# A gated feed-forward turned round: the weights stand in TensorE, 512 tokens pass through

## The edit

Only `phase_ffn` and the order in which the host lays out its weights are changed. Gate and up weights now stand in PE (128 hidden values at a time) while 512 tokens pass through, so `h` comes out with the hidden values on the partitions and the tokens along the row. The host puts the hidden units in such an order that the four members of a selection group lie on one partition in four consecutive blocks of 128; a block of four such units is compared, ranked and selected as a whole with rows of 512 tokens, now contiguous. The kept `hk` is already the stationary operand that the product with `w_down` needs, so the transposes of `hk` and their copies are gone. There are 32 units (4 batches x 8) and 8 blocks; PE does the product with `w_down` two blocks behind, every four units. Gate and up weights come in four transfers, each with a semaphore of its own, and the loops are unrolled instead of run by `Fori`.

```diff
@@ -1849,194 +1849,236 @@
 
 def phase_ffn(nc, st, wgu_in, wd_in, y):
 
-    FQ = FF // 4
+    CH = FF // P
+    MB = CH // 4
+    HB = B * MB
+    UN = HB * 4
+    KB = 3
+    LD = 2
+    WP = FF // 4
     with ExitStack() as ctx:
         sb, ps, sem = opener(nc, ctx, "ff")
...
-        xt = sb("xt", [P, 2, KD, P])
-        sg = sb("sg", [P, 2, 512])
-        h = sb("h", [P, 2, FF])
-        a = sb("a", [P, 2, FF])
-        cm = sb("cm", [P, 2, 3, 2, FQ], BF16)
-        ef = sb("ef", [P, 2, 2, 2, FQ], BF16)
-        sm = sb("sm", [P, 2, 4, FQ], BF16)
-        hk = sb("hk", [P, 2, FF])
-        ht = sb("ht", [P, 2, FF // P, P])
+        xt = sb("xt", [P, 2, KD, L])
+        sg = sb("sg", [P, 2, L])
+        h = sb("h", [P, 2, 4, L])
+        a = sb("a", [P, 2, 4, L])
+        cm = sb("cm", [P, 2, 3, 2, L], BF16)
+        ef = sb("ef", [P, 2, 2, 2, L], BF16)
+        sm = sb("sm", [P, 2, 4, L], BF16)
+        hk = sb("hk", [P, KB, 4, L])
         stats = sb("stats", [P, NT, 6])
-        p_t = ps("p_t", [P, 512])
+        p_t = [ps(f"p_t{i}", [P, 512]) for i in range(2)]
         p_g = [ps(f"p_g{i}", [P, 512]) for i in range(2)]
         p_u = [ps(f"p_u{i}", [P, 512]) for i in range(2)]
-        p_h = [ps(f"p_h{i}", [P, 512]) for i in range(2)]
-        p_y = ps("p_y", [P, 512])
+        p_y = [ps(f"p_y{i}", [P, 2, D]) for i in range(2)]
         block = ctx.enter_context(nc.Block())
 
-        def quads(ap):
-            return ap.rearrange("p (m s) -> p s m", s=4)
+        def tile_after(q):
+
+            b, c = divmod(q, CH)
+            n = (b + 1) * TB + c - (CH - TB)
+            return n if c >= CH - TB and n < NT else None
 
         @block.sync
         def _(sp):
-            sp.dma_start(wgu[:, :, :, :], wgu_in).then_inc(w_ld, 16)
+            for i in range(FF // WP):
+                sp.dma_start(wgu[:, :, :, i * WP:(i + 1) * WP], wgu_in[:, :, :, i * WP:(i + 1) * WP]).then_inc(w_ld[i], 16)
             sp.dma_start(wd[:, :, :], wd_in).then_inc(wd_ld, 16)
-            sp.wait_ge(w_ld, 16)
+            for i in range(FF // WP):
+                sp.wait_ge(w_ld[i], 16)
             sp.wait_ge(wd_ld, 16)
 
         @block.vector
         def _(dve):
             finish_stats(nc, st, None, dve, eps, root, rstd)
 
-            def normalise(n, u):
-                dve.wait_ge(xt_ps, n + 1)
-                dve.tensor_scalar(xn[:, u, :], st.x[:, ds(n, 1), :], st.mv[:, ds(n, 1), 0], st.rstd[:, ds(n, 1)],
+            def normalise(n):
+                if n >= 2:
+                    dve.wait_ge(xt_ps, n - 1)
+                dve.tensor_scalar(xn[:, n % 2, :], st.x[:, n, :], st.mv[:, n, 0:1], st.rstd[:, n:n + 1],
                                   ALU.subtract, ALU.mult).then_inc(xn_ok, 1)
 
-            def gate(n, u):
-                for j in range(2):
-                    dve.wait_ge(sg_ok, 2 * n + j + 1)
-                    dve.wait_ge(u_ps, 2 * n + j + 4)
-                    dve.tensor_tensor(h[:, u, j * 512:(j + 1) * 512], sg[:, j, :], p_u[j][:, :],
-                                      ALU.mult).then_inc(h_ok, 1)
-
-            def compare(n, u):
-                dve.wait_ge(abs_ok, 2 * n + 4)
-                dve.wait_ge(s_ok, 4 * n + 1)
-                v = quads(a[:, u, :])
-                dve.tensor_tensor(cm[:, u, 0], v[:, 0:4:2], v[:, 1:4:2], ALU.is_ge).then_inc(c_ok, 1)
+            def gate(q):
+                i, s = divmod(q, 4)
+                dve.wait_ge(sg_ok, q + 1)
+                dve.wait_ge(u_ps, q + 1)
+                if i >= 2:
+                    dve.wait_ge(abs_ok, q - 7)
+                    dve.wait_ge(k_ok, q - 7)
+                dve.tensor_tensor(h[:, i % 2, s, :], sg[:, q % 2, :], p_u[q % 2][:, :], ALU.mult).then_inc(h_ok, 1)
+
+            def compare(i):
+                u = i % 2
+                dve.wait_ge(abs_ok, 4 * i + 4)
+                if i >= 2:
+                    dve.wait_ge(s_ok, 4 * (i - 1))
+                v = a[:, u]
                 dve.tensor_tensor(cm[:, u, 1], v[:, 0:2], v[:, 2:4], ALU.is_ge).then_inc(c_ok, 1)
                 for s in range(2):
                     dve.tensor_tensor(cm[:, u, 2, s], v[:, s], v[:, 3 - s], ALU.is_ge).then_inc(c_ok, 1)
-
-            def select(n, u):
-                hv, kv = quads(h[:, u, :]), quads(hk[:, u, :])
-                dve.wait_ge(ht_ps, 2 * n + 1)
+                dve.tensor_tensor(cm[:, u, 0], v[:, 0:4:2], v[:, 1:4:2], ALU.is_ge).then_inc(c_ok, 1)
+
+            def select(i):
+                u = i % 2
+                if i >= KB:
+                    dve.wait_ge(y_ps, i - KB + 1)
                 for s, (least, op) in enumerate(((2.0, ALU.is_ge), (1.0, ALU.is_ge), (0.0, ALU.is_ge),
                                                  (1.0, ALU.is_le))):
-                    dve.wait_ge(s_ok, 4 * n + s + 6)
-                    dve.scalar_tensor_tensor(kv[:, s], sm[:, u, s], least, hv[:, s], op, ALU.mult).then_inc(k_ok, 1)
-
-            def take_stats(n, u):
-                dve.wait_ge(y_ok, n + 2)
-                dve.bn_stats(stats[:, ds(n, 1), :].rearrange("p o s -> p (o s)"),
-                             y[:, ds(n, 1), :].rearrange("p o d -> p (o d)")).then_inc(stat, 1)
-
-            pipeline(dve, NT, 2, (0, normalise), (3, compare), (2, gate), (3, select), (5, take_stats))
+                    dve.wait_ge(s_ok, 4 * i + s + 1)
+                    dve.scalar_tensor_tensor(hk[:, i % KB, s], sm[:, u, s], least, h[:, u, s], op,
+                                             ALU.mult).then_inc(k_ok, 1)
+
+            def take_stats(b):
+                for n in range(b * TB, (b + 1) * TB):
+                    dve.wait_ge(y_ok, n // 2 + 1)
+                    dve.bn_stats(stats[:, n, :], y[:, n, :]).then_inc(stat, 1)
+
+            for n in range(TB):
+                normalise(n)
+            for q in range(UN):
+                gate(q)
+                if q % 4 == 0 and q >= 4:
+                    compare(q // 4 - 1)
+                if q % 4 == 3 and q >= 4:
+                    select(q // 4 - 1)
+                if tile_after(q) is not None:
+                    normalise(tile_after(q))
+                if q % CH == CH - 1 and q // CH >= 2:
+                    take_stats(q // CH - 2)
+            compare(HB - 1)
+            select(HB - 1)
+            take_stats(B - 2)
+            take_stats(B - 1)
             dve.wait_ge(stat, NT)
             for n in range(NT):
                 dve.bn_aggr(st.mv[:, n, :], stats[:, n, :]).then_inc(agg, 1)
 
         @block.gpsimd
         def _(pool):
-            pool.sem_inc(k_ok, 5)
-
-            def sums(n, u):
-                c, e = cm[:, u], ef[:, u]
-                pool.wait_ge(c_ok, 4 * n + 9)
-
-                pool.tensor_tensor(e[:, 0], c[:, 1], c[:, 2], ALU.add).then_inc(ef_ok, 1)
-                for s in range(2):
-                    pool.tensor_tensor(e[:, 1, s], c[:, 1, s], c[:, 2, 1 - s], ALU.add).then_inc(ef_ok, 1)
-                pool.wait_ge(ef_ok, 3 * n + 7)
-                pool.wait_ge(k_ok, 4 * n + 1)
-
-
-                pool.tensor_tensor(sm[:, u, 0], c[:, 0, 0], e[:, 0, 0], ALU.add).then_inc(s_ok, 1)
-                pool.tensor_tensor(sm[:, u, 1], e[:, 0, 1], c[:, 0, 0], ALU.subtract).then_inc(s_ok, 1)
-                pool.tensor_tensor(sm[:, u, 2], c[:, 0, 1], e[:, 1, 0], ALU.subtract).then_inc(s_ok, 1)
-                pool.tensor_tensor(sm[:, u, 3], c[:, 0, 1], e[:, 1, 1], ALU.add).then_inc(s_ok, 1)
-
-            pipeline(pool, NT, 2, (3, sums))
+            for i in range(HB):
+                u = i % 2
+                c, e, m = cm[:, u], ef[:, u], sm[:, u]
+                pool.wait_ge(c_ok, 4 * i + 3)
+                if i >= 2:
+                    pool.wait_ge(s_ok, 4 * (i - 1))
+                pool.tensor_tensor(e[:, 0], c[:, 1], c[:, 2], ALU.add).then_inc(e_ok, 1)
+                pool.tensor_tensor(e[:, 1, 0], c[:, 1, 0], c[:, 2, 1], ALU.add).then_inc(e_ok, 1)
+                pool.wait_ge(c_ok, 4 * i + 4)
+                pool.wait_ge(e_ok, 3 * i + 1)
+                if i >= 2:
+                    pool.wait_ge(k_ok, 4 * (i - 1))
+                pool.tensor_tensor(m[:, 0], c[:, 0, 0], e[:, 0, 0], ALU.add).then_inc(s_ok, 1)
+                pool.tensor_tensor(m[:, 1], e[:, 0, 1], c[:, 0, 0], ALU.subtract).then_inc(s_ok, 1)
+                pool.tensor_tensor(e[:, 1, 1], c[:, 1, 1], c[:, 2, 0], ALU.add).then_inc(e_ok, 1)
+                pool.wait_ge(e_ok, 3 * i + 2)
+                pool.tensor_tensor(m[:, 2], c[:, 0, 1], e[:, 1, 0], ALU.subtract).then_inc(s_ok, 1)
+                pool.wait_ge(e_ok, 3 * i + 3)
+                pool.tensor_tensor(m[:, 3], c[:, 0, 1], e[:, 1, 1], ALU.add).then_inc(s_ok, 1)
 
         @block.scalar
         def _(act):
-            act.sem_inc(y_ok, 1)
             finish_stats(nc, st, act, None, eps, root, rstd)
...
-            def take_x(n, u):
-                act.wait_ge(xt_ps, n + 3)
-                act.wait_ge(u_ps, 2 * n + 1)
```

(170 more changed lines are left out.)

## The computation

```python
def _L1_ffn_ref(x, w_gate, w_up, w_down):          # (256,1024) (256,1024) (1024,256)
    def _sparsify_2to4(h):
        B, S, I = h.shape
        g = h.reshape(B, S, I // 4, 4)
        a = jnp.abs(g)
        _, idx = jax.lax.top_k(a, 2)
        pos = jnp.arange(4)
        mask = (pos == idx[..., 0:1]) | (pos == idx[..., 1:2])
        return (g * mask.astype(g.dtype)).reshape(B, S, I)
    h = jax.nn.silu(jnp.einsum('bsh,hi->bsi', x, w_gate)) * jnp.einsum('bsh,hi->bsi', x, w_up)
    h_sparse = _sparsify_2to4(h)
    return jnp.einsum('bsi,ih->bsh', h_sparse, w_down)
...
x = x + _layernorm(_L1_ffn_ref(_layernorm(x, axis=-1), L1_ffn_w_gate, L1_ffn_w_up, L1_ffn_w_down), axis=-1)
```

## The kernel as it stood

| | |
|---|---|
| time, median of 3 runs | 1948.14 us (1941.48 to 1952.88) |
| the profiled execution, its span | 1949.5 us |
| PE busy over the span | 1468.6 us (75%) |
| DVE, ACT, POOL busy over the span | 947.3, 669.6, 634.0 us |
| DMA of the phase's weights issued | at 1719.07 us of the span |
| first matmul of the phase (a transpose of `xn`) | at 1730.33 us |
| last copy of the phase's output out of PSUM | at 1932.20 us |
| from 1760 to 1900 us: PE busy | 140.00 of 140 us, granted clock 1.00 |
| from 1712 to 1722 us, from 1722 to 1740 us: granted clock | 0.50, 0.61 |

### Profiler output for the unedited kernel

One profiled execution on the slowest core, in us unless ns is written; L12 is line 12 of the kernel. 1 busy time (PEld: TensorE's weight loads), 2 busy tenths in 40 slices (PEclk: granted clock), 3 DMA queues, 4 the chain that ended last, 5 costly groups with the idle time before them and its releaser, 6 DMA issues. The chain is left out here.

```text
span 1949.5 us, 52041 instructions
## 1 busy us (share of the span) xinstructions
PE 1468.6 (75%) x16473; PEld 999.9 (51%) x16474; DVE 947.3 (49%) x2823; ACT 669.6 (34%) x1957; POOL 634.0 (33%) x664
## 2 busy tenths in 40 slices
PE   5661137874566398999989809799999999839995
PEld 3351137753322266666667606466665666516663
DVE  3562966567821144444445444344443444346664
ACT  3430014334211133333333313444544454333333
POOL 0000013621277355555556614802103000024443
PEclk9765558986577699999999959899998999969998
DMA  2199920000033388889886530000000000010001
GB/s 70 46 86 52 390 113 1 1 6 2 27 129 126 120 198 203 208 203 211 208 194 109 88 108 1 6 1 1 1 1 3 1 1 1 1 65 0 0 0 43
DMA packets 114521, 147.48 MB, mean 76 GB/s; under 512 B 43008, under 2 KB 94464, under 8 KB 114176
## 3 DMA queue, kind: packets, MB, share of 16 engines
q1 hardware_dynamic: 63600, 89.60, 18.5%
q0 software_dynamic: 27648, 34.21, 10.2%
q10 hardware_dynamic: 23184, 22.57, 4.3%
HBM read 138.87 MB, written 67.24 MB: 106 GB/s over the span
## 5 line engine op out<-in xcount | busy, mean ns | idle before, releaser
L1331 POOL DMA_INDIRECT sum_dram<-ex_y,ex_idx x160 | 249.1, 1557 | 214.2 <-DMA sum_dram<-ex_y,ex_idx 143.1
L1376 PE MATMUL ex_p_gv<-ex_w,ex_xt 128*128 x640 | 223.8, 473 | 23.0 <-ACT ex_xt L1403 11.6
L1718 DVE TENSOR_REDUCE at_nm<-at_p_s 128x1 f32<-128x128 f32 (+3 forms) x256 | 125.5, 491 | 177.6 <-PE at_p_s L1797 171.6
L1763 ACT ACTIVATE at_pr<-at_p_s,at_nm 128x128 f32<-128x128 f32 (+3 forms) x256 | 135.2, 528 | 213.5 <-DVE at_nm L1718 212.7
L1795 PE MATMUL at_p_s<-at_kt,at_qz 128*128 128x256 f32 (+3 forms) x512 | 183.4, 442 | 11.4 <-POOL at_vp L1698 9.7
L1816 PE MATMUL at_p_o<-at_pt,at_vp 128*32 128x128 f32 x1280 | 187.8, 278 | 0.0
L1387 PE MATMUL ex_p_y<-ex_w,ex_ht 128*128 x640 | 165.7, 382 | 0.1
L1816 PEld LDWEIGHTS at_p_o<-at_pt,at_vp 128*32 128x32 f32 x1280 | 119.3, 109 | 81.3 <-issue 81.3
L1376 PEld LDWEIGHTS ex_p_gv<-ex_w,ex_xt 128*128 128x128 f32 x640 | 109.8, 191 | 71.8 <-issue 38.0
L1387 PEld LDWEIGHTS ex_p_y<-ex_w,ex_ht 128*128 128x128 f32 x640 | 118.9, 190 | 46.1 <-issue 12.9
L1805 PE MATMUL at_p_t<-cst,at_pr 128*128 128x128 f32 x640 | 126.5, 296 | 0.8 <-ACT at_pr L1763 0.8
(11 more groups left out here) (255 smaller groups left out, 2832.7 us busy)
## 6 DMA issues: line engine op xcount, KB each, us to landing
ex_w<-in_w_x SPq DMA_DIRECT2D x160, 608.0 KB
xs_dram<-zeros SPq DMA_DIRECT2D x40, 538.0 KB, 7.6
ex_xs<-xs_dram ACTq DMA_DIRECT2D x160, 134.5 KB
kvb_dram<-kvb SPq DMA_DIRECT2D x4, 1088.0 KB
mkv<-kvb_dram SPq DMA_DIRECT2D x64, 68.0 KB
sum_dram<-ex_y,ex_idx POOLq DMA_INDIRECT x160, 4.3
sum_dram<-zeros SPq DMA_DIRECT2D x4, 538.0 KB, 9.0
x_res<-in_x SPq DMA_DIRECT2D x4, 512.0 KB, 6.9
```

The lines of the kernel that those rows point to most:

```text
L1331: pool.indirect_dma_start(sum_dram[k % 2], bass.IndirectOffsetOnAxis(idx[k][:, 0:1], 0), y[k][:, :], None, compute_op=ALU.add).then_inc(ad ...
L1376: last = pe.matmul(p_gv[k % 2][:, 0:2 * FE], xt[:, k % 2, c, :], w_[:, ds(w, 1), c * 2 * FE:(c + 1) * 2 * FE].rearrange("p o f -> p (o f)" ...
L1718: dve.tensor_reduce(nm[:, i % SB, :], p_s[i % SB][:, 0:nk * P], AX.X, ALU.max, negate=True).then_inc(max_ok, 1)
L1763: act.activation(pr[:, i % PB, 0:nk * P], p_s[i % SB][:, 0:nk * P], ACT.Exp, bias=nm[:, i % SB, :], accum_out=se[:, j % 2, i % H:i % H + 1 ...
```

## A guess before measuring

The prediction took the phase to be bound by TensorE. Gains of 14 (transposes), 6 (start), 4 (filling and clock) and 1 us (end) summed to 25 us, giving 1923 us, between 1908 and 1938.

## Measured

The edit cost 0.98% of the run time.

The changed kernel took 1967.75 us (median of 4 runs, 1962.45 to 1969.65), the kernel before 1947.99 us (4 runs, 1941.48 to 1952.88). The ratio is 1.0098, 95% interval 1.0074 to 1.0122: slower by 1.0%, where 1923 us was predicted. The profiled execution has a span of 1965.5 us.

The account below looks back on a forecast made before the run.

Parts of the forecast that it names:

- the other engines hide behind: Steady part of the phase: TensorE is never idle at full clock, with the other engines' work hidden behind it.
- the small transposes of the input apart: Steady step of one tile before the change: 11.2 us of TensorE work, leaving out the input's small transposes.
- follow each other without a lag: Start of the changed phase: units run without a lag at first, part of the 4 us expected back.
- transposes of the kept values gone: TensorE's steady path: 16 transposes of the kept values at 0.87 us each are removed, 14 us gained.
- earlier start: Phase start: with weights in quarters the first unit begins near 1725 us, not waiting until 1730.33 us; 6 us gained.
- filling and clock: First matmul to last gate or up: 180 us against 170 at steady cadence, filling and low clock; 4 us back.
- end: Behind the last gate: compare (6.5 us), rank (about 9 us) and select, mostly covered by two w_down blocks; 1 us gained.
- strongest way to the other side: Block comparisons, two PSUM banks each, GpSimd: TensorE stalls 5 us in 8 blocks, 40 us, about 1963 us; slower 0.04.

## Looking back

### Why the prediction was wrong

The prediction was 1923 us, between 1908 and 1938, from a gain of 25 us; the kernel came out at 1967.75 us, 19.8 us slower than before.

**The main cause.** In the changed kernel TensorE waits 37.0 us, in 12 places, at the transposes of the next batch's input tiles. Its queue has them right behind the gate and up matmuls of a unit (128 hidden values of 512 tokens), and VectorE's queue has the normalise that they need behind the gate product of the same unit, and at two of four tiles behind the block's comparisons or its selection as well. With VectorE's normalise moved out of the way, for all four tiles of a batch at once and with a buffer for each, nothing else changed, the phase went from 237.3 to 180.5 us and the kernel took 1912.3 us, against 1946.8 us for the kernel before in the same job. That order was in the diff: in the kernel before, `pipeline` normalised a tile first in a step and turned it round one step later; after, both belong to the same unit.

**The clock.** Of the 56.9 us between 237.3 and 180.5 us 37.0 us are waits. Another 16.5 us are matmuls at 1.2 GHz behind the longer waits, by the timeline: per batch 2.8 to 3.0 us in the unit behind the first wait (3.42 us for gate against 1.71, and 1.1 to 1.3 us in up, counted to its end) and 2.5 to 2.8 us behind the last (gate and up 5.89 us against 3.43, or `w_down` 9.6 to 9.7 us against 6.9). The rest is 3.4 us. About half of it is the transposes at that clock (0.48 us to the next matmul against 0.22), and nearly half the matmul in front of a wait, which no longer overlaps its successor by 0.16 us. Behind every wait of 3.6 or 6.4 us the clock was low; with the normalise only moved ahead of VectorE's gate product it was so behind one of three waits of 2.8 us, and with the normalise just behind that product once in 12 waits of 1.2 to 1.7 us. What decides between such cases these runs don't show.

**The step that failed** is that "the other engines hide behind" TensorE, with "the small transposes of the input apart" and units that "follow each other without a lag". The transposes were left out of the steady step and stand in the sum with at most their own 3.5 us of TensorE's time (16 x 0.22, part of the 170); the wait in front of them was put at nothing, and VectorE's order of work was not followed. It was 37.0 us, with 16.5 us of low clock behind it.

**The other terms**, taken from the kernel without these waits (180.5 us, 33.5 us less than the 214.0 us before), were right in sign; the first fits and the other three were too small:

| term | predicted | measured | how |
|---|---|---|---|
| transposes of the kept values gone | 14 | 13.9 | 16 x 0.87 us; the rest of the cadence unchanged, 3.43 us a unit, 6.91 us a `w_down` block |
| earlier start | 6 | 7.6 | first transposes 11.3 us after the issue; now first gate at 4.6 us, four tiles (0.9 us) done by then; with gate and up weights in one transfer and TensorE waiting for all weights again, and the normalise ahead of the gate product, the phase was 8.1 us longer than with that order and the quarters (199.2 against 191.2) |
| filling and clock | 4 | 6.4 | before 180.0 us for 170.5 of work; now 150.2 us for 147.0 |
| end | 1 | 5.6 | last up to aggregation: before 22.7 us with 12.1 of work; now 25.7 us with 20.7 |

The work in these rows is counted at the steady cadence: now 32 x 3.43 + 5 x 6.91 + 12 x 0.22 us ahead of the end and three blocks of 6.91 us in it. The 6 us of the start set a first gate near 1725 us against the first transpose at 1730.33 us, which is 5.3 us; the first gate of the kernel before came at 1732.01 us. The end was mis-sized: TensorE's work behind the last gate grew from 12.1 to 20.7 us and covers the last block's selection better than was taken. Of the pieces that it covers, the changed kernel shows the last block's comparisons with 3.5 us (1929.54 to 1933.08 us), where the prediction had 6.5, and GpSimd's ranks with 10.6 us (1932.03 to 1942.63 us), where it had 9. Without the missed step the change would have been worth more than forecast.

**The prediction's strongest way to the other side** had nearly the right size (40 us of stalls) by another mechanism, and that is luck. It held that a block's comparisons delay the gates, and TensorE would stall at gate and up for want of a PSUM bank, in each of 8 blocks. The stalls are at the input's transposes, in three batches. VectorE's comparisons and GpSimd do lengthen them (3.6 and 1.8 us of the first 6.45 us wait), but with the transposes fed early no gate or up matmul waits for the comparisons of any block.

**Ready matmuls stay behind one that waits.** In the changed kernel gate matmuls with every operand ready stood 6.45 us behind two transposes. The Trainium skill, TensorE: Matmul & The Clock Gate, Part 3, says under the mechanism that matmuls start and end strictly in program order, and the traces agree. The same page, Part 1, names the two levels of 1.2 and 2.4 GHz; the gate at 3.42 and 1.71 us is a factor of 2.

**What stays open.** The code ahead of the phase is the same in all kernels, yet the phase began between 1711.7 and 1719.1 us in the six profiled executions. Differences of a few us between medians are therefore not read here, and the terms are taken inside the phase.

### What to carry to other kernels

When a stage is moved from "one step ahead" into the step that uses its neighbours, follow each engine's queue in order and ask what stands in front of every wait: here a transpose of 0.2 us that nothing needed soon held a queue of ready matmuls for 6 us. Put the producers of the next round (here a 0.4 us normalise, with a buffer for each tile of the round) ahead of the long block-wise work on the producing engine. A change that loses a little overall can hide a larger gain and a larger loss: here -33.5 and +56.9 us in the phase, told apart by moving one call and giving it two more buffers.

### What the runs showed of the hardware

- Contiguous comparisons run 1.6 times as fast on VectorE. With the four members of a group side by side in a row (every fourth float32), 512 results took 1105 ns in the kernel before; with whole rows for a member, 512 results took 683 ns and 1024 took 1216 ns. The Trainium skill, SBUF — State Buffer, Door 1: The DMA port swizzle, says that SBUF has lines of 16 bytes, that accesses to the same line go at full rate, and that each step to a new one costs extra, so that 4 float32 are the reach; the members of one kind stood 16 bytes apart. The trace rows agree with it. The view of groups by line of the changed kernel: count | busy us, mean ns | idle before, releaser.

```profile
L1973 POOL TENSOR_TENSOR ff_ef<-ff_cm 128x1024 bf16<-128x1024 bf16 x8 | 24.3, 3034 | 154.4 <-DVE ff_cm L1927 154.4
...
L1927 DVE TENSOR_TENSOR ff_cm<-ff_a 128x512 bf16<-128x512 f32 x16 | 10.3, 683 | 0.0
L1928 DVE TENSOR_TENSOR ff_cm<-ff_a 128x1024 bf16<-128x1024 f32 x8 | 9.7, 1216 | 0.0
L1925 DVE TENSOR_TENSOR ff_cm<-ff_a 128x1024 bf16<-128x1024 f32 x8 | 9.7, 1216 | 0.0
```

- GpSimd's sum didn't scale with its width: 1151 ns for 512 results in the kernel before and 1166 ns in the changed one, but 3034 ns for 1024, 2.6 times as much. The runs don't show why.
- VectorE's normalise takes 0.41 us alone and 2.21 us where it meets GpSimd's long sum, ending within 0.2 us of that sum's end; beside a later part of that sum, or one of 1.2 us, it took 0.95 to 0.98 us, with the same distance between the ends. The gate product, with one operand in PSUM, takes 0.68 us beside the long sum and 0.69 us alone. The Trainium skill, GPSIMD Engine Reference, 1. Specifications, says that GpSimd shares its SBUF interfaces with VectorE and contends with its two-port modes and its instructions with two SBUF inputs. The gate product has one SBUF input and was not slowed, which agrees; that the normalise ran in a two-port mode no trace here shows, only that it was held.
